# Attention stage: the order of turned scores and row units on TensorE

### What is the reference?

```python
h = jnp.concatenate([tok(x), txt], axis=1)          # [16, 640, 256]
Q, K, V = (split(layernorm(h) @ W.T + b) ...)       # 16 heads, d_k = 16
scores = jnp.einsum('bhqd,bhkd->bhqk', Q, K) / math.sqrt(D_K)
scores = jnp.where(causal, scores, -jnp.inf)
weights = jax.nn.softmax(scores, axis=-1)
attn = jnp.einsum('bhqk,bhkd->bhqd', weights, V)
h = h + attn @ Wo.T + bo
h = h + ffn(layernorm(h))                            # 16 experts
```

### What does the change do?

In each head, the first turned unit is issued ahead of row unit 0 instead of behind it, and the second ahead of row unit 2 instead of behind it. Nothing else differs.

```diff
-                    if nxt:
-                        rows_of_scores(b + 1, 1 - s, r, 0)
                     if cur:
                         if b < 2 and r == 0:
                             pe.wait_ge(ones_set[b], 16)
                         turned_scores(b, s, r, 0)
+                    if nxt:
+                        rows_of_scores(b + 1, 1 - s, r, 0)
...
+                    if cur:
+                        turned_scores(b, s, r, 1)
                     if nxt:
                         rows_of_scores(b + 1, 1 - s, r, 2)
-                    if cur:
-                        turned_scores(b, s, r, 1)
                     if nxt:
                         rows_of_scores(b + 1, 1 - s, r, 3)
```

### What did one profiled run look like?

One profiled execution on the slowest core, in us unless ns is written; L12 is line 12 of the kernel. 1 busy time (PEld: TensorE's weight loads), 2 busy tenths in 40 slices (PEclk: granted clock), 3 DMA queues, 4 the chain that ended last, 5 costly groups with the idle time before them and its releaser, 6 DMA issues.

```text
span 3578.0 us, 61940 instructions
## 1 busy us (share of the span) xinstructions
PE 3465.2 (97%) x24532; PEld 2914.4 (81%) x24532; DVE 2803.1 (78%) x6495; ACT 1033.7 (29%) x1606; POOL 536.9 (15%) x795
## 2 busy tenths in 40 slices
PE   7999999999999997899999999999999999999998
PEld 7999845555555554899999999999999999999996
DVE  6778788888888882768777777778877778878876
ACT  4565555556565554210110010010011011011012
POOL 0000123232323232200000000000000000000002
PEclk9999999999999998899999999999999999999999
DMA  6667544444444431300000000000000000000000
GB/s 217 236 228 245 185 104 93 111 93 109 94 103 95 104 77 53 103 1 23 8 15 23 8 16 23 8 15 23 8 16 23 8 17 21 8 23 16 14 3 23
DMA packets 99518, 232.08 MB, mean 65 GB/s; under 512 B 13399, under 2 KB 53975, under 8 KB 99223
## 3 DMA queue, kind: packets, MB, share of 16 engines
q1 hardware_dynamic: 99228, 228.13, 21.9%
HBM read 153.71 MB, written 74.38 MB: 64 GB/s over the span
## 4 chain that ended last, share of the span: by engine, by line
PE 56%; DVE 3%; issue 1%; ACT 0%; DMA 0%; POOL 0%; POOLq 0%; DVEq 0%
PE c_q_ps L1682 12%; PE c_q_ps L1684 12%; PE c_q_ps L1683 12%; PE c_y_ps L1740 4%; PE c_y_ps L1741 4%; PE c_y_ps L1742 4%; PE c_y_ps L1717 2%; PE c_y_ps L1712 1%; DVE c_h_res L1656 1%; PE c_x_ps L1702 1%; PE c_x_ps L1703 1%; PE c_x_ps L1704 1%; PE c_x_ps L1762 1%; PE c_x_ps L1761 1%; PE c_x_ps L1751 1%
## 5 line engine op out<-in xcount | busy, mean ns | idle before, releaser
L1682 PE MATMUL c_q_ps<-c_p_hi,c_xt_hi 128*128 128x384 f32 x2560 | 889.4, 347 | 9.8 <-DVE c_qkv L1500 4.9
L1684 PE MATMUL c_q_ps<-c_p_hi,c_xt_lo 128*128 128x384 f32 x2560 | 869.7, 340 | 0.0
L1683 PE MATMUL c_q_ps<-c_p_lo,c_xt_hi 128*128 128x384 f32 x2560 | 867.3, 339 | 0.0
L837 DVE TENSOR_REDUCE b_neg_max<-ab_ps 128x1 f32<-128x512 f32 (+3 forms) x1536 | 685.1, 482 | 103.9 <-PE ab_ps L956 73.4
L1682 PEld LDWEIGHTS c_q_ps<-c_p_hi,c_xt_hi 128*128 128x128 f32 x2560 | 485.8, 190 | 44.6 <-issue 10.7
L1683 PEld LDWEIGHTS c_q_ps<-c_p_lo,c_xt_hi 128*128 128x128 f32 x2560 | 486.0, 190 | 25.4
L1684 PEld LDWEIGHTS c_q_ps<-c_p_hi,c_xt_lo 128*128 128x128 f32 x2560 | 485.5, 190 | 0.0
L1503 DVE SCALAR_TENSOR_TENSOR c_qkv<-c_q_ps,c_w,c_qkv 128x384 f32<-128x384 f32 x600 | 368.5, 616 | 105.7 <-PE c_q_ps L1684 102.2
L1503 DVE SCALAR_TENSOR_TENSOR c_qkv_odd<-c_q_ps,c_w,c_qkv_odd 128x384 f32<-128x384 f32 x525 | 323.6, 616 | 93.7 <-PE c_q_ps L1684 79.9
L1656 DVE SCALAR_TENSOR_TENSOR c_h_res<-c_y_ps,c_wn,c_h_res 128x256 f32<-128x256 f32 x609 | 293.2, 481 | 44.3 <-PE c_y_ps L1742 10.9
L800 ACT ACTIVATE b_ex_odd<-ab_ps 128x1024 f32<-128x1024 f32 (+1 forms) x256 | 248.6, 971 | 174.7 <-PE ab_ps L976 170.2
(11 more groups left out here) (229 smaller groups left out, 6094.8 us busy)
## 6 DMA issues: line engine op xcount, KB each, us to landing
a_x_in<-x_t SPq DMA_DIRECT2D x16, 2048.0 KB, 9.4
s_pieces<-a_pieces SPq DMA_DIRECT2D x16, 1920.0 KB, 7.0
s_h<-a_h SPq DMA_DIRECT2D x16, 640.0 KB, 11.1
s_v<-a_v_out SPq DMA_DIRECT2D x16, 640.0 KB, 8.1
b_v_in<-s_v SPq DMA_DIRECT2D x16, 640.0 KB, 12.2
b_h<-s_h SPq DMA_DIRECT2D x16, 640.0 KB, 4.0
s_h<-b_h SPq DMA_DIRECT2D x16, 640.0 KB, 2.9
c_h_ln<-s_h SPq DMA_DIRECT2D x16, 640.0 KB, 3.9
```

The source lines that it names most:

```text
L837: last = nc.vector.tensor_reduce(neg_max[:, g % 2, j, to:to + 1], mx_bank[:, unit % 2 if b else 0, col:col + k1 - k0], AX.X, ALU.max, nega ...
L1682: nc.tensor.matmul(dst, xt_hi[:, s, c, rows], p_hi[:, c, e], start=(c == 0), stop=False)
L1683: nc.tensor.matmul(dst, xt_hi[:, s, c, rows], p_lo[:, c, e], start=False, stop=False)
L1684: last = nc.tensor.matmul(dst, xt_lo[:, s, c, rows], p_hi[:, c, e], start=False, stop=(c == NC - 1))
```

### What were the times without the change?

| | before |
|---|---|
| median of 3 runs | 3581.3 us (3569.22 to 3581.68) |
| profiled execution, its own time | 3579.73 us |
| profiled execution, span | 3578.0 us |
| mean granted TensorE clock | 0.982 |
| TensorE busy | 3465.2 us (97%) |
| VectorE busy | 2803.1 us (78%) |
| ScalarE busy | 1033.7 us (29%) |
| GpSimd busy | 536.9 us (15%) |

### What happened to the run time?

Change in run time: +0.86%.

| | before | after |
|---|---|---|
| median | 3579.39 us (3569.22 to 3581.68, 4 runs) | 3607.06 us (3602.17 to 3607.87, 4 runs) |
| ratio of after to before | | 1.0086, 95% interval 1.0071 to 1.010 |
| profiled execution, its own time and span | 3579.73 us, 3578.0 us | 3602.17 us, 3600.5 us |
| mean granted TensorE clock | 0.982 | 0.985 |

The change costs 27.7 us.

What follows compares the result with a forecast made beforehand. The prediction took a TensorE–VectorE loop through the row units of scores to set the pace. One turned unit, 0.38 us, over 60 rounds made 23 us, 21 after some absorption, on 3581: 3602 us, range 3580 to 3618.

Steps and rivals of the forecast that it cites:

- The loop that sets the pace: Attention stage: TensorE to last head's unit 2, VectorE to next head's unit 1, TensorE's unit 3; first leg grows 0.38 us.
- Every round loses one turned unit: Rounds of four heads: 60 x 0.38 us is 23 us; some rounds absorb a little, so 21 us on 3581.
- VectorE's stretch is on the loop wherever it has no gap: From last head's unit 2, after 0.24 or 0.20 us idle, VectorE runs gapless through the cut into the next head.
- The other heads' units 0 and 2 come late too: Heads other than a round's last: these row units come late, but VectorE has gaps behind them; no loss was counted.
- The wait at unit 2 is filled by the turned unit: TensorE, next head: the turned unit fills the 0.31 us wait; unit 3 still waits for unit 1's equally later read.
- The way to no loss: Next head's unit 2 wait really filled, unit 3 waiting no longer: gives back up to about 19 us, so 3562 us.

### Why the loss came, and where the prediction's steps held and failed

Row units are the scores from which VectorE reads the row maxima; turned units are the scores that go to ScalarE. Four heads are a round, and after each round VectorE cuts its maxima into bf16 pieces with five small operations, while GpSimd masks the exponentials of another batch's round.

The main cause: the second turned unit of the last head of each round of four now stands ahead of row unit 2, and VectorE gets that row unit later, just when its longest stretch without a gap begins. With this one swap of eight made alone the kernel took 3605.96 us beside 3575.48 us before, 30.5 us slower, which is the whole loss of the change (27.7 us, ratio 1.0086). GpSimd's masks have a large part in its size: with them left out of both orders the change costs 11.6 us.

- *The loop that sets the pace runs from TensorE to the last head's unit 2, over VectorE's cut of the maxima to the next head's unit 1, and back to TensorE's unit 3.* The place was right: TensorE's weight loads at the next head's units 2 and 3 waited 0.53 us together and now wait 1.30 us, and the single swap gives the loss.
- *Every round loses one turned unit, 0.38 us, and 60 rounds make 23 us, of which 21 stay.* The sum came near the 27.7 us, which is in part luck: its one term was mis-sized, and the masks stood in it nowhere. In the third and fourth round of a batch, whose first head also carries an output projection, the loss is 0.73 and 0.66 us. The 0.73 us are the turned unit's 0.38 us plus 0.35 us of VectorE's own: from the start of unit 2's read to that of unit 1's it took 727.58 - 724.73 = 2.85 us before and 718.18 - 714.98 = 3.20 us after, because the cast of 20 maxima fell into GpSimd's masks and took 0.67 us where it took 0.16 us. In the first and second round the loss is 0.47 and 0.42 us; with the last head's second swap alone it was 0.21 and 0.43 us, so the first round did absorb a part of the 0.38 us.
- *VectorE's stretch is on the loop wherever it has no gap.* This was only half of it. In the third and fourth round TensorE, busy with the projection, delivers unit 1 just as VectorE gets there. Without GpSimd's masks VectorE had 0.41 us to spare at that point in the old order; the turned unit then fits in, and these rounds lose nothing (16.17 against 16.18 us). The old kernel's masks had used up that slack at no cost to it. Over the kernel the change costs 11.6 us without masks (3583.09 against 3571.5 us) and 27.7 us with them.
- *The other heads' units 0 and 2 come late too, but VectorE has gaps behind them.* This step failed for the first head's unit 0 in rounds whose first head has no projection. In a round with a projection the first cut operation takes 0.59 us and hides the later unit; in the other rounds that operation takes 0.17 us, and VectorE then waits 0.29 us for unit 0, and the cast behind it takes 0.38 us in place of 0.17 us. This swap alone made the kernel 9.4 us slower (3584.38 against 3574.98 us), and all seven swaps but the last head's second 15.2 us. These costs don't add to the 30.5 us: with the last head's swap made, VectorE arrives later anyway, and in the changed kernel it reads that unit 0 without a wait. The six swaps that are left cost 4.3 us. The length of the rounds puts it in the first round of a batch (13.61 against 13.37 us, and 15 x 0.24 is 3.6 us); which of the six makes it stays open.
- *The wait at unit 2 is filled by the turned unit, but unit 3 still waits.* It held in the main: the wait at unit 2 shrank from 0.31 to 0.17 us, about half of it filled, and nothing of it came back in the time. The way to no loss that was named against the forecast, that unit 3 waits no longer than it did, did not come about.

On the masks: the cut operations read and write SBUF on VectorE. While GpSimd's masks ran they took up to 0.67 us; with the masks left out the first two averaged 0.17 to 0.18 us. The maxima, read from PSUM, kept their mean of 482 ns in both kernels. The Trainium skill, in SBUF — State Buffer, section Who interferes with whom, says that GpSimd and some VectorE operations (those with two SBUF inputs, and copies and casts in a two-port mode) share one pair of ports, which whoever comes first holds for its whole instruction. The trace agrees: the held cast ended up to 0.51 us late, less than one mask's mean of 0.64 us. That the masks ran does not by itself make a cast long: in the kernel before, the cast of 0.16 us ran within their 3.01 us too. An estimate that shares a run of five masks out evenly has the second end at 727.45 us there, and the cast began at 727.42; in the changed kernel it has the fourth end at 718.23 us, and the held cast ended at 718.27.

### What carries over to other kernels?

When two engines pass buffers back and forth, find the leg where the receiving engine has its longest run without a gap, and issue what feeds the start of that run first; work for an engine with slack can stand behind it. Look at every kind of round before calling a gap safe: the same swap was free in rounds with a projection and cost 0.5 us in those without. Follow up a small operation whose length jumps between two values in the trace: here it was held by another engine, and a shift of 0.6 us against that engine's start (717.60 - 715.84 = 1.76 us behind it, where it was 727.42 - 726.25 = 1.17 us) moved it from 0.16 to 0.67 us.

### What did the runs show of the hardware?

A VectorE cast of 128x20 numbers averaged 0.17 us with the masks left out and took up to 0.67 us among GpSimd's affine_selects of 128x512 (0.64 us each), though some casts among them stayed at 0.16 us. Taking all masks away, 192 us of GpSimd's busy time, changed the old order's time by no more than the runs resolve (ratio 0.9994, 0.9985 to 1.0003), yet took 16 of the 27.7 us off the price of the change: contention that cost nothing where there was slack cost time as soon as the slack was gone.
